# One decoder layer on one core: the attention pipeline's steps in another order on four engines

## The chip, the cores and the metric

The kernel runs on one core of a Trainium2 chip. The metric is the device time of one execution in microseconds. The profile is that of one execution on that core.

## The reference, cut to what matters

A decoder layer over x of 16 sequences of 128 rows and 256 columns. Three parts, each with a residual and a layer norm behind it: differential self-attention with rope and a group norm, a cross-attention to a context of 64 columns without a mask, and a mixture of experts.

```python
out = sdpa(q1, k1) - lam * sdpa(q2, k2)              # 16 heads, halves of 8 columns
y = out.transpose(0, 2, 1, 3).reshape(b, e, s)       # then a group norm, gamma, beta
x = _layernorm(x + y @ wo.T)
weights = softmax(einsum('bkgsd,bktd->bkgst', q, k) / scale)   # cross: 32 query, 8 key heads
x = _layernorm(x + einsum('bkgst,bktd->bkgsd', weights, v))
x = _layernorm(x + experts(x))                       # 8 routed (top 2) and 2 shared experts
```

## The kernel before, in words

The attention is a software pipeline over the 16 sequences b. Each engine runs a loop of 23 bodies, n from 0 to 22, and body n holds the steps of several sequences at once: those of b = n are the first (x turned, q and k projected, rope), those of n - 1 the self-attention's maxima, of n - 2 its exponentials, values and mix, of n - 3 the output projection and the first norm, of n - 4 the cross-attention, of n - 5 its mix, of n - 6 the second norm and x turned again, of n - 7 the router. `live(n - k)` asks whether that sequence exists. The order of the calls in each engine's `body` is the order on that engine; nothing reorders them, and engines meet only through semaphores.

Both attentions do the scores twice. `max_scores` (TensorE) fills a bank with q by k for one f of eight, and `largest` (VectorE) reduces it to each row's negated maximum, which goes into the stacked q as one more column; `restack` turns the stacked q with it, and `exp_scores` makes the scores again, turned, with the maximum taken off, for `exp` (ScalarE). For self-attention each `exp_scores` begins with a product of all 128 rows that adds the mask. The products of step f use the 32 rows of the array that begin at 32 x (f % 4). q and k are held as a high and a low float16 part: `q_high`, `k_high` on ScalarE, `q_low`, `k_low` on GpSimd; k's parts are turned by a transposing DMA that SyncE issues (`stack_k`, line 272). SyncE's own order of steps stays.

The eight PSUM banks are shared. `RINGS` lists who uses a bank (or a pair of banks) and in which order within a body; the second field is how many bodies the sequence lies back, the third is f. `Turns` makes TensorE wait for the reader of the use before. A is self-attention, C the cross-attention: am, cm are the banks of maxima, ae, ce those of exponentials; aqT, cqT the turned q, are, cre the turned q with its maximum; v, qk the projections, xT, yT, x2T turned inputs, out the output projection, rt the router, gm the mean over groups; apv, cpv the values, abk, cbk their back transposes.

Steps that the prediction follows: `rope_sum` (line 346, GpSimd) ends rope; `group_scale` (395 to 406) is six small operations on GpSimd that wait for `group_out` (757, VectorE) behind `group_mean` (1030, TensorE), and `group_norm` (415) applies them before `y_T` (1037). `stack_q` and `restack` are line 942, `back_T` 1023, `values_self` 999, `values_cross` 1013, `exp_scores` 979 (mask) and 985, `max_scores` 968, `largest` 707, `keep_warm` 1071 (products without use, in some bodies of the filling and the emptying). `v_in` (496, ScalarE) copies project_v's bank, in which x_T (908) comes next. `split_low` (227, VectorE) and `split_high` (218, ScalarE) split the shared experts' weights, half a piece in each of twelve bodies.

Of the kernel before, what the change touches and what calls it, by code (L numbers as in the profile page):

```python
# [65 lines left out]
LAST = B + 1  # L66
# [44 lines left out]
def build(nc, a, out):  # L111
    ctx = ExitStack()
    sems = ExitStack()
    with sems, ctx:
# [212 lines left out]
        def _(pool):  # L327
# [110 lines left out]
            def body(n):  # L438
# [9 lines left out]
                if live(n - 6):  # L448
                    power(C.mv, C, n - 6, C.s_mv)
                if live(n - 3):  # L450
                    cross_k_low(n - 3)
                if live(n - 6) and n - 6 < B - 1:
                    normalise(C.y, C.mv, C, n - 6, x2_ready)
# [19 lines left out]
        def _(act):  # L473
# [97 lines left out]
            def body(n):  # L571

                if live(n - 5):
                    ot_in(C, n - 5, 1)
# [3 lines left out]
                if live(n - 1):  # L578
                    q_high(n - 1)
                    k_high(n - 1)  # L580
# [5 lines left out]
                if live(n - 2):  # L586
                    exp(A, n - 2, 4)
                    exp(A, n - 2, 5)
                    exp(A, n - 2, 6)
                if live(n - 2):  # L590
                    exp(A, n - 2, 7)
                if live(n - 3):
                    cross_k_high(n - 3)
                if live(n - 2):
                    ot_in(A, n - 2, 0)
                    ot_in(A, n - 2, 1)
                if live(n - 4):
                    exp(C, n - 4, 0)
                    exp(C, n - 4, 1)
                if live(n - 1):  # L600
                    v_in(n - 1)
                if live(n - 4):
                    exp(C, n - 4, 2)
                    exp(C, n - 4, 3)
                if live(n - 6):
                    x2_high(n - 6)
                if live(n):
                    x_high(n)
                if live(n - 4):
                    exp(C, n - 4, 4)  # L610
                    exp(C, n - 4, 5)
                if live(n - 3):
                    cross_q_high(n - 3)
                if live(n - 4):
                    exp(C, n - 4, 6)
                    exp(C, n - 4, 7)
                if live(n - 3) and n < LAST:
# [3 lines left out]
                k, half = divmod(n - SHARED_HIGH, 2)  # L621
# [1299 lines left out]
```

## Time and profile before

| | us |
|---|---|
| median of 3 runs | 826.72 |
| fastest and slowest of them | 823.91, 830.41 |
| the profiled execution: first to last instruction | 822.2 |
| its TensorE, VectorE, ScalarE, GpSimd busy | 754.9, 520.6, 489.4, 310.4 |

The runs' times include what lies around the first and the last instruction; of the profiled execution its span is recorded. The attention ends shortly after 410 us, the rest is the experts.

### The profile page before, as it was taken

The page shows a single profiled execution, that of the slowest core. Times are in us where ns is not written, and L with a number is a line of the kernel's source. Part 1 is how long each engine was busy: PE and PEld are TensorE (multiplying, and loading weights), DVE is VectorE, ACT ScalarE, POOL GpSimd, SP SyncE. Part 2 cuts the span into 40 slices and gives each one's busy share as a digit, 9 for nine tenths or more (in the row PEclk, how much of TensorE's full clock was granted, in tenths as well). Part 3 has the DMA queues.
Part 4 walks back from the last instruction along what each step waited for, and adds up shares of the span by engine and source line. Part 5 has one row for each costly group of instructions (what it writes and reads, how often), then busy time and mean ns, then how long its engine had stood idle before and what let it go on. Part 6 is the DMA issues. An engine that isn't in the chain of part 4 may idle for free. (4 is left out here: it accounts for less than half of the span.)

```text
span 822.2 us, 19613 instructions
## 1 busy us (share of the span) xinstructions
PE 754.9 (92%) x7442; PEld 497.1 (60%) x7442; DVE 520.6 (63%) x1191; ACT 489.4 (60%) x914; POOL 310.4 (38%) x480
## 2 busy tenths in 40 slices
PE   6888999999999999998789899989999999999993
PEld 4454555555555555554546455667887878878652
DVE  3347688888888888875469775754444444444353
ACT  2345677777777877774345554545555556555343
POOL 3124345555555555554201871003232232232222
PEclk9998899999999999999999999999999999999997
DMA  4333121323132332100035774412332332323321
GB/s 126 92 78 47 33 46 47 78 48 78 46 80 46 78 47 47 28 14 14 2 107 162 232 247 149 162 56 40 52 46 47 47 49 50 47 46 46 66 96 64
DMA packets 72264, 59.38 MB, mean 72 GB/s; under 512 B 43248, under 2 KB 67056, under 8 KB 72176
## 3 DMA queue, kind: packets, MB, share of 16 engines
q1 hardware_dynamic: 65024, 48.79, 23.7%
q0 software_dynamic: 7152, 9.34, 6.9%
q8 instruction: 64, 1.05, 0.5%
q14 instruction: 24, 0.20, 0.1%
HBM read 31.04 MB, written 18.68 MB: 60 GB/s over the span
## 5 line engine op out<-in xcount | busy, mean ns | idle before, releaser
L1405 POOL DMA_INDIRECT acc<-y_sb,xin x39 | 60.5, 1552 | 216.5 <-ACT y_sb L1473 216.5
L1726 PE MATMUL ps<-wr,xr_hi 128*128 x624 | 129.3, 299 | 0.0
L1444 ACT ACTIVATE th<-ps 128x384 f32<-128x384 f32 (+1 forms) x118 | 58.0, 491 | 109.9 <-PE ps L1726 105.0
L1726 PE MATMUL ps<-xg_hi,wsh 128*128 128x512 f16 x320 | 102.7, 383 | 4.8 <-DVE xg_lo L1591 4.8
L707 DVE TENSOR_REDUCE a_qs<-ps 128x4 f16<-128x512 f32 x128 | 84.8, 688 | 18.1 <-PE ps L968 18.0
L707 DVE TENSOR_REDUCE c_qs<-ps 128x4 f16<-128x512 f32 x128 | 84.3, 694 | 16.2 <-PE ps L968 14.9
L1726 PE MATMUL ps<-wr,xr_lo 128*128 x312 | 93.4, 299 | 0.0
L551 ACT ACTIVATE a_pt<-ps 128x512 f32<-128x512 f32 x128 | 74.8, 596 | 26.0 <-PE ps L985 23.2
L1598 DVE SCALAR_TENSOR_TENSOR th<-th,ps 128x384 f32<-128x384 f32 (+1 forms) x118 | 65.3, 553 | 34.2 <-ACT th L1444 34.1
L551 ACT ACTIVATE c_pt<-ps 128x512 f32<-128x512 f32 x128 | 69.8, 602 | 18.2 <-PE ps L985 17.6
L1685 DVE COPY ht<-ps 128x512 f16<-128x512 f16 x39 | 16.6, 425 | 93.7 <-PE ps L1805 93.7
L1726 PE MATMUL ps<-wr,ht 128*128 x585 | 70.3, 273 | 0.9 <-issue 0.9
L1726 PEld LDWEIGHTS ps<-wr,xr_hi 128*128 128x128 f16 x624 | 59.4, 98 | 18.2
L1726 PEld LDWEIGHTS ps<-wr,ht 128*128 128x128 f16 x585 | 57.1, 98 | 8.0 <-issue 1.3
L1726 PE MATMUL ps<-xg_lo,wsh 128*128 128x512 f16 x160 | 61.2, 382 | 0.0
L1726 PE MATMUL ps<-wsh,ht_hi 128*128 128x256 f16 x320 | 54.7, 273 | 4.2 <-DVE ht_lo L1603 4.1
L1603 DVE TENSOR_TENSOR hs<-th,hs 128x384 f16<-128x384 f32 x78 | 38.4, 492 | 29.1 <-ACT hs L1449 29.1
L1726 PEld LDWEIGHTS ps<-xg_hi,wsh 128*128 128x128 f16 x320 | 31.6, 99 | 40.0 <-issue 5.9
L1449 ACT ACTIVATE hs<-th 128x384 f16<-128x384 f32 x78 | 36.6, 470 | 31.9 <-DVE th L1598 31.9
L979 PE MATMUL ps<-mask,id 128*128 128x512 f16 x128 | 50.7, 396 | 3.3 <-ACT a_qt L545 3.3
L985 PE MATMUL ps<-a_qt,a_kt 32*128 32x128 f16 x512 | 51.6, 221 | 0.0
L985 PEld LDWEIGHTS ps<-a_qt,a_kt 32*128 32x128 f16 x512 | 29.1, 94 | 33.3 <-issue 33.3
(207 smaller groups left out, 1689.8 us busy)
## 6 DMA issues: line engine op xcount, KB each, us to landing
wst<-in_wx SPq DMA_DIRECT2D x30, 640.0 KB, 4.7
xs<-zero SPq DMA_DIRECT2D x13, 387.0 KB, 4.6
xin<-xs SPq DMA_DIRECT2D x39, 129.0 KB, 2.1
acc<-x_row SPq DMA_DIRECT2D x4, 512.0 KB, 4.1
x_row<-acc SPq DMA_DIRECT2D x8, 256.0 KB, 5.0
out<-x_row SPq DMA_DIRECT2D x8, 256.0 KB, 2.1
x_row<-in_x SPq DMA_DIRECT2D x1, 1536.0 KB, 8.7
wst<-in_wqkvT SPq DMA_DIRECT2D x1, 768.0 KB, 5.0
```

The lines of the kernel that those rows point to most:

```text
L551: act.activation(t.pt[:, f, :, :].rearrange("p j n -> p (j n)"), score_bank(t, "e", b, f), ACT.Exp, scale=(E // HEADS if t is A else SD) * ...
L707: dve.tensor_reduce(t.qs[:].rearrange("p (c i) s -> p c i s", i=NI)[:, c:c + 4, f % 4, USED], score_bank(t, "m", b, f).rearrange("p (j n) ...
L979: pe.matmul(o.rearrange("p (j n) -> p j n", j=NI), id16[:], mask4[:].unsqueeze(1).to_broadcast([P, NI, P]), start=True, stop=False, skip_g ...
L985: ins = pe.matmul(o[:, j * P:(j + 1) * P], t.kt[r, b % 2, c, :], t.qt[r, c, :], start=t is C, stop=True, skip_group_check=t is A)
L1405: pool.indirect_dma_start(acc, bass.IndirectOffsetOnAxis(ap=row, axis=0), y_sb[:, n % 2, :], None, compute_op=ALU.add).then_inc(f_acc, 16)
L1444: act.activation(th[:, k % 2, 0:n], gate[:, k % 2, 0:n], ACT.Silu, scale=1.0 / WSCALE).then_inc(f_th, 1)
L1449: act.activation(dst, th[:, k % 2, 0:dst.shape[-1]], ACT.Copy).then_inc(f_hhi, 1)
L1598: dve.scalar_tensor_tensor(out=t, in0=t, scalar=1.0 / WSCALE, in1=up[:, k % 2, 0:n], op0=ALU.mult, op1=ALU.mult).then_inc(f_hid, 1)
L1603: dve.tensor_tensor(dst, th[:, k % 2, 0:dst.shape[-1]], hi, ALU.subtract).then_inc(f_hlo, 1)
L1685: dve.tensor_copy(ht[:, HALVES[1][0]:, :, :].rearrange("p j r n -> p (j r n)"), htp[1]).then_inc(f_hTin[1], 1)
L1726: ins = pe.matmul(o, l[x], r[y], start=(first and n == 0), stop=(last and n == m - 1), skip_group_check=not (first and last))
```

## The change

It alters the order of calls in the bodies of four engines and, with it, the order of banks in `RINGS`. No product, copy or transfer is added to a sequence or taken from it; only some `keep_warm` products of body 1 are more. Some steps change their body: q_high, k_high, q_low and k_low from n - 1 to n, the cross k's two parts from n - 3 to n - 2, the second half of the cross values from n - 4 to n - 5, the router from n - 7 to n - 6. The copy of the turned cross q, which VectorE made from body 17 on, is always ScalarE's.

TensorE's order in a full body, s for score steps with their f (eA exponentials of self-attention, mC maxima of cross-attention, and so on):

```text
before: eA0 mC2 eA1 mC3 route eA2 mC4 eA3 mC5 y_T stack_q(A) eA4 mC6 mC7 eA5 back_T(C,1)
        eA6 eA7 restack(C) out_project mA0 mA1 values_self(0) values_self(1) eC0 eC1 mA2 mA3
        project_v back_T(A,0) back_T(A,1) eC2 mA4 eC3 mA5 x2_T x_T mA6 eC4 eC5
        values_cross(0) eC6 eC7 mA7 project_qk stack_q(C) group_mean values_cross(1)
        restack(A) mC0 mC1 back_T(C,0)
after:  eA0 mC2 eA1 mC3 values_cross(1) eA2 mC4 eA3 mC5 stack_q(A) y_T eA4 mC6 eA5 mC7
        back_T(C,1) eA6 restack(C) eA7 mA0 mA1 out_project x2_T values_self(0) eC0 mA2 mA3
        eC1 values_self(1) eC2 mA4 project_v eC3 mA5 mA6 x_T back_T(A,0) back_T(A,1) eC4
        mA7 eC5 project_qk eC6 stack_q(C) values_cross(0) restack(A) group_mean eC7
        mC0 mC1 route back_T(C,0)
```

The diff, cut to its core (TensorE's calls are the list above):

```diff
--- before.py
+++ after.py
@@ -55,9 +55,10 @@
          ("ae", 2, 7), ("ce", 4, 0), ("ce", 4, 1), ("ce", 4, 2), ("ce", 4, 3), ("ce", 4, 4), ("ce", 4, 5),
          ("ce", 4, 6), ("ce", 4, 7))),
     (1, (("aqT", 1, 0), ("v", 1, 0), ("xT", 0, 0), ("qk", 0, 0), ("are", 1, 0))),
-    (1, (("rt", 7, 0), ("cre", 4, 0), ("x2T", 6, 0), ("cqT", 3, 0))),
+    (1, (("cre", 4, 0), ("x2T", 6, 0), ("cqT", 3, 0), ("rt", 6, 0))),
     (1, (("apv0", 2, 0), ("abk0", 2, 0), ("cpv0", 4, 0), ("cbk0", 4, 0))),
-    (1, (("yT", 3, 0), ("cbk1", 5, 0), ("out", 3, 0), ("apv1", 2, 0), ("abk1", 2, 0), ("gm", 2, 0), ("cpv1", 4, 0))),
+    (1, (("cpv1", 5, 0), ("yT", 3, 0), ("cbk1", 5, 0), ("out", 3, 0), ("apv1", 2, 0), ("abk1", 2, 0),
+         ("gm", 2, 0))),
 )
 ITERATIONS = B + 7
 WARM = 240
@@ -439,31 +440,30 @@
 
                 if live(n - 3):
...
@@ -439,31 +440,30 @@
 
                 if live(n - 3):
                     group_norm(n - 3)
-                if live(n - 1):
-                    q_low(n - 1)
-                if live(n - 4):
-                    cross_v(n - 4)
-                if live(n - 1):
-                    k_low(n - 1)
                 if live(n - 6):
                     power(C.mv, C, n - 6, C.s_mv)
-                if live(n - 3):
-                    cross_k_low(n - 3)
                 if live(n - 6) and n - 6 < B - 1:
                     normalise(C.y, C.mv, C, n - 6, x2_ready)
+                if live(n - 4):
+                    cross_v(n - 4)
                 if live(n - 5):
                     cross_add(n - 5)
                 if live(n - 3):
                     power(A.mv2, A, n - 3, A.s_mv2)
                     normalise(A.y2, A.mv2, A, n - 3, x1_ready)
                 if live(n - 2):
-                    mix_sub(n - 2)
+                    cross_k_low(n - 2)
                 if live(n - 3):
                     cross_q_low(n - 3)
                 if live(n - 2):
+                    mix_sub(n - 2)
+                if live(n):
+                    rope_sum(n)
+                if live(n - 2):
                     group_scale(n - 2)
                 if live(n):
-                    rope_sum(n)
+                    q_low(n)
+                    k_low(n)
 
             for n in range(ITERATIONS):
                 body(n)
@@ -570,14 +570,11 @@
 
             def body(n):
 
...
+                if live(n - 2):
+                    exp(A, n - 2, 0)
+                    exp(A, n - 2, 1)
                 if live(n - 5):
                     ot_in(C, n - 5, 1)
-                if live(n - 2):
-                    exp(A, n - 2, 0)
-                    exp(A, n - 2, 1)
-                if live(n - 1):
-                    q_high(n - 1)
-                    k_high(n - 1)
...
                 if live(n - 2):
                     exp(A, n - 2, 7)
-                if live(n - 3):
-                    cross_k_high(n - 3)
+                    cross_k_high(n - 2)
+                if live(n - 6):
+                    x2_high(n - 6)
                 if live(n - 2):
                     ot_in(A, n - 2, 0)
-                    ot_in(A, n - 2, 1)
                 if live(n - 4):
                     exp(C, n - 4, 0)
                     exp(C, n - 4, 1)
+                if live(n - 2):
+                    ot_in(A, n - 2, 1)
+                if live(n - 4):
+                    exp(C, n - 4, 2)
                 if live(n - 1):
                     v_in(n - 1)
                 if live(n - 4):
-                    exp(C, n - 4, 2)
                     exp(C, n - 4, 3)
...
                 if live(n - 1):
                     reqt_in(A, a_one, n - 1)
+                if live(n - 4):
+                    exp(C, n - 4, 7)
+                if live(n):
+                    q_high(n)
+                    k_high(n)
...
@@ -814,8 +815,15 @@
                 if live(n - 4):
                     largest(C, n - 4, 0)
                     largest(C, n - 4, 1)
+                k, half = divmod(n - SHARED_HIGH - 3, 2)
+                if 0 <= k < NSH * 3:
+                    split_low(dve, k, k, wsh[:, k // 3, k % 3, 1, :], wsh[:, k // 3, k % 3, 0, :], half)
+                if live(n - 4):
                     largest(C, n - 4, 2)
                     largest(C, n - 4, 3)
...
+                    largest(A, n - 1, 6)
                 if live(n):
                     x_low(n)
                 if live(n - 2):
-                    spread(A, A.y, A.bn, n - 2, A.s_y, A.s_bn)
-                if live(n - 1):
-                    largest(A, n - 1, 6)
-                if live(n - 2):
-                    moments(A, A.bn, A.mv, n - 2, A.s_bn, A.s_mv)
+                    mix_divide(n - 2)
+                    mix_lambda(n - 2)
                 if live(n - 1):
                     largest(A, n - 1, 7)
                 if live(n - 2):
-                    group_in_square(n - 2)
-                    group_in_mean(n - 2)
+                    mix_half(n - 2, 1)
+                    mix_half(n - 2, 0)
                 if live(n):
                     rope_free(n)
                     rope_second(n)
-                if live(n - 5):
-                    spread(C, C.y, C.bn, n - 5, C.s_y, C.s_bn)
-                if live(n - 2):
+                    rope_first(n)
+                    rope_straight(n)
+                if live(n - 2):
+                    spread(A, A.y, A.bn, n - 2, A.s_y, A.s_bn)
+                    moments(A, A.bn, A.mv, n - 2, A.s_bn, A.s_mv)
+                    group_in_square(n - 2)
+                    group_in_mean(n - 2)
                     group_out(n - 2)
-                if live(n):
-                    rope_first(n)
-                if live(n - 5):
-                    cross_moments(n - 5)
-                if live(n - 3) and n >= LAST:
-                    qm_in(C, c_one, n - 3)
-                if live(n):
-                    rope_straight(n)
 
...
```

## Rows read from the trace of the kernel before

**Rows 1.** The page: span, TensorE's busy share, granted clock in tenths over 40 slices.

```profile
span 822.2 us, 19613 instructions
...
PE 754.9 (92%) x7442; PEld 497.1 (60%) x7442; DVE 520.6 (63%) x1191; ACT 489.4 (60%) x914; POOL 310.4 (38%) x480
...
PEclk9998899999999999999999999999999999999997
```

**Rows 2.** Windows: stretch and length, busy us of each engine (instructions), clock, DMA.

```profile
100.09:354.95 254.86, 238.27 (x3146) 141.07 (x3147) 221.27 (x546) 199.90 (x381) 144.59 (x261) 1.00 0.26 54
...
206.18:227.39 21.21, 19.99 (x264) 11.86 (x264) 18.59 (x47) 16.78 (x33) 12.15 (x23) 1.00 0.19 45
```

**Rows 3.** Timeline of TensorE in one body: start us, us, work [idle before, releaser].

```profile
208.96 0.44 PE L1037 MATMUL ps<-id,a_yn 128*128 128x128 f32 x2
...
209.51 0.62 PE L942 MATMUL ps<-id,a_qs 128*128 128x128 f16 x8
...
211.34 0.63 PE L1023 MATMUL ps<-id,c_ot 128*128 128x128 f32 x4
...
211.80 0.38 PE L979 MATMUL ps<-mask,id 128*128 128x512 f16 x1
...
219.88 0.23 PE L968 MATMUL ps<-a_kt,a_qm 24*128 24x128 f16 x1 [0.37 <-DVE a_qs L707]
...
220.63 1.07 PE L1013 MATMUL ps<-c_pt,c_v 128*32 128x512 f32 x8 [0.17 <-DVE a_t L727]
...
224.66 1.07 PE L1013 MATMUL ps<-c_pt,c_v 128*32 128x512 f32 x8 [0.38 <-DVE a_g L757]
...
226.55 0.66 PE L1023 MATMUL ps<-id,c_ot 128*128 128x128 f32 x4
...
227.39 0.39 PE L979 MATMUL ps<-mask,id 128*128 128x512 f16 x1 [0.19 <-ACT a_qt L545]
```

**Rows 4.** Timeline of TensorE, the same body: groups of small products and their successors.

```profile
214.29 0.41 PE L968 MATMUL ps<-a_kt,a_qm 24*128 24x128 f16 x8
...
214.63 0.64 PE L999 MATMUL ps<-a_pt,a_v 128*32 128x256 f32 x8
...
216.49 0.24 PE L985 MATMUL ps<-c_qt,c_kt 32*128 32x128 f16 x2
...
216.86 0.28 PE L916 MATMUL ps<-wq_hi,a_xt_hi 128*128 128x256 f16 x1
```

**Rows 5.** Timeline of VectorE, a pair of reductions and a weight split.

```profile
211.11 1.29 DVE L707 TENSOR_REDUCE c_qs<-ps 128x4 f16<-128x512 f32 x2
...
352.12 0.79 DVE L227 SCALAR_TENSOR_TENSOR wsh<-wst,wsh 128x640 f16<-128x640 f32 x1
```

**Rows 6.** GpSimd: group scale, rope sum, norm, low half; group scale beside a split.

```profile
203.37 0.19 POOL L395 TENSOR_TENSOR a_gw<-a_g 128x1 f32<-128x1 f32 x1 [1.79 <-DVE a_g L757]
...
205.84 1.26 POOL L346 TENSOR_TENSOR a_rq<-a_rq,a_r 128x512 f32<-128x512 f32 x1
...
207.09 0.88 POOL L415 TENSOR_SCALAR a_yn<-a_y,a_gsc,a_gbi 128x128 f32<-128x128 f32 x2
...
208.78 0.67 POOL L351 TENSOR_TENSOR a_qs<-a_rq,a_qs 128x256 f16<-128x256 f32 x1 [0.82 <-ACT a_qs L504]
...
352.15 0.81 POOL L395 TENSOR_TENSOR a_gw<-a_g 128x1 f32<-128x1 f32 x1 [1.24 <-DVE a_g L757]
```

**Rows 7.** Tile a_kt from 100 to 350 us, and TensorE's one wait for it.

```profile
DMA to landing us min/median/max: 3.0/3.0/4.8
...
236.42 0.41 PE L968 MATMUL ps<-a_kt,a_qm 24*128 24x128 f16 x8 [0.85 <-issue]
```

**Rows 8.** Timeline of TensorE: ends of the pipeline's filling and of its emptying.

```profile
74.03 0.39 PE L979 MATMUL ps<-mask,id 128*128 128x512 f16 x1 [0.78 <-ACT a_qt L545]
...
100.09 0.39 PE L979 MATMUL ps<-mask,id 128*128 128x512 f16 x1 [0.19 <-ACT a_qt L545]
...
371.75 0.40 PE L968 MATMUL ps<-c_kt,c_qm 24*128 24x128 f16 x8 [0.96 <-DVE c_qm L696]
```

More of the change, by code:

```diff
@@ L577, in body @@
                     exp(A, n - 2, 1)
-                if live(n - 1):
-                    q_high(n - 1)
-                    k_high(n - 1)
+                if live(n - 5):
+                    ot_in(C, n - 5, 1)
                 if live(n - 2):
@@ L611, in body @@
                     exp(C, n - 4, 5)
+                    exp(C, n - 4, 6)
                 if live(n - 3):
-                    cross_q_high(n - 3)
-                if live(n - 4):
-                    exp(C, n - 4, 6)
-                    exp(C, n - 4, 7)
-                if live(n - 3) and n < LAST:
                     qm_in(C, c_one, n - 3)
@@ L834, in body @@
                     reqt_in(C, c_one, n - 4)
-                if live(n - 3):
-                    add_self(n - 3)
                 if live(n - 1):
@@ L840, in body @@
                 if live(n - 3):
+                    add_self(n - 3)
+                if live(n - 5):
+                    spread(C, C.y, C.bn, n - 5, C.s_y, C.s_bn)
+                if live(n - 3):
                     spread(A, A.y2, A.bn2, n - 3, A.s_add, A.s_bn2)
+                if live(n - 1):
+                    largest(A, n - 1, 2)
+                if live(n - 3):
                     moments(A, A.bn2, A.mv2, n - 3, A.s_bn2, A.s_mv2)
                 if live(n - 1):
-                    largest(A, n - 1, 2)
                     largest(A, n - 1, 3)
-                if live(n - 2):
-                    mix_divide(n - 2)
-                    mix_lambda(n - 2)
-                if live(n - 1):
                     largest(A, n - 1, 4)
-                if live(n - 2):
-                    mix_half(n - 2, 1)
-                    mix_half(n - 2, 0)
+                if live(n - 5):
+                    cross_moments(n - 5)
                 if n - 6 == B - 1:
@@ L892, in _ @@
                 body(n)
-                k, half = divmod(n - SHARED_HIGH - 2, 2)
-                if 0 <= k < NSH * 3:
-                    split_low(dve, k, k, wsh[:, k // 3, k % 3, 1, :], wsh[:, k // 3, k % 3, 0, :], half)
         @block.tensor
@@ L1086, in body @@
                     keep_warm(2)
-                if live(n - 7):
-                    route(n - 7)
+                if live(n - 5):
+                    values_cross(n - 5, 1)
                 if live(n - 2):
@@ L1154, in body @@
                     max_scores(A, n - 1, 4)
+                    project_v(n - 1)
                 if live(n - 4):
@@ L1189, in body @@
                     keep_warm(10, a_one)
+                if live(n - 4):
+                    values_cross(n - 4, 0)
+                if live(n - 1):
+                    restack(A, a_one, n - 1)
+                if 1 <= n < 3:
+                    keep_warm(16)
                 if live(n - 2):
                     group_mean(n - 2)
-                if n >= LAST and live(n - 3):
+                if live(n - 4):
+                    exp_scores(C, n - 4, 7)
+                if live(n - 3):
                     max_scores(C, n - 3, 0)
@@ L1196, in body @@
                     keep_warm(8)
-                if live(n - 4):
-                    values_cross(n - 4, 1)
-                if live(n - 1):
-                    restack(A, a_one, n - 1)
-                if 1 <= n < 3:
-                    keep_warm(16)
-                if live(n - 3) and n < LAST:
-                    max_scores(C, n - 3, 0)
-                    max_scores(C, n - 3, 1)
+                if live(n - 6):
+                    route(n - 6)
                 if live(n - 4):
```

87 lines of the change are left out of this document (42 added, 45 removed).

## The prediction

> **What bounds the kernel now.** I read the page first, for the whole: TensorE is busy for 92% of a span of 822.2 us, so a change that removes no product can gain only where TensorE waits, and in this stage that is what has to be found [rows 1]. The change touches only the attention pipeline, which ends shortly after 410 us; the expert stage behind it keeps its program, and I take it as shifted, not changed. The filled pipeline is the stretch from 100.09 to 354.95 us: 12 bodies in 254.86 us, so 21.24 us each, all at the full granted clock [rows 2]. In one of them (206.18 to 227.39) TensorE is busy 19.99 us, VectorE 18.59, ScalarE 16.78 and GpSimd 12.15 of 21.21 [rows 2]. No engine is full, and each body takes the same time to a few hundredths: that is the picture of a loop of waits through several engines, not of one engine's throughput.
>
> Next the timeline of TensorE in that body. Its visible waits are 0.37 us at 219.88 (a score bank, behind a VectorE reduction), 0.17 at 220.63, 0.38 at 224.66 and 0.19 at 227.39, together 1.11 [rows 3]. Each wait is longer than its bracket, because the pipeline drains first. The last transposes of a body start at 226.55 and the next step 0.84 us later; the same four transposes earlier in the body have their successor 0.46 us after their start (211.34, 211.80): the wait is 0.38, not 0.19 [rows 3]. So I add 0.2 to each of the four, 0.8. And y_T at 208.96 has its successor only at 209.51, at the end of q_low on GpSimd (208.78 plus 0.67), where two such transposes need 0.27: 0.28 more without any bracket [rows 3, 6]. The sum is 2.2 us, and TensorE's own pace is 21.2 - 2.2 = 19.0 us per body.
>
> What holds the loop together is GpSimd. Its group scale starts at 203.37 and keeps it until rope_sum can start at 205.84 (2.5 us), rope_sum takes 1.26, then group_norm; behind these come ScalarE's high halves, q_low at 208.78 and with it stack_q(A) on TensorE at 209.51 [rows 3, 6]. From the group scale's start to stack_q are 6.1 us, and everything VectorE does next (the copy of the turned q, y_low, the last cross reductions, and so on through the body to the mean that opens the next group scale) stands behind it in its strict order.
>
> **Part by part.** *Products.* Same products, so only neighbours count. Small products on different 32-row groups of the array run together: two steps take 0.34 us (214.29 to 214.63) and four steps 0.37 (216.49 to 216.86) [rows 4]. Both orders have six groups outside the masks; the new one gives max C 7 a mask's step to pair with, hangs max A 0 and 1 on the eighth mask, and leaves exp C 6 alone in a group. By these pitches the sum moves by less than 0.3 us either way; I take -0.2, for 18.8 us of pace.
>
> *TensorE's waits.* gmean's copy no longer stands ahead of values_cross 1, which moves to the next body behind exp/max 1, where scores were waiting anyway; restack(A) now has the mean, exp C 7, max C 0/1, the router and a back transpose behind it (some 1.3 us, where ScalarE's copy needs 1.1) instead of only the last two; mA 7 stands far behind its bank's reader. So the waits at 219.88, 224.66 and 227.39 go; the one at 220.63, where values_cross 0 waits for the mix, stays. The moved q_high, k_high, q_low and k_low run at the end of the body that made rope's sum, so stack_q(A) finds its q ready. New waits: x_T now follows project_v by only two small steps and shares its bank, so it waits for v_in, which on ScalarE stands behind two exponentials: worked through, 0.4 us, of which half is hidden by VectorE's backlog ahead of project_qk. And the mean, moved behind values_cross 0, waits for VectorE: rope's four steps now stand ahead of spread and moments.
>
> *The new loop*, once around, from y_T. Transposes and ScalarE's high part to y_low: 0.95. y_low 0.35. Then VectorE in order: ten reductions at 0.6 each (a pair is 1.29 with 0.69 for the last) 6.1 [rows 5]; cross divide and mix 0.9; copy of the turned cross q 0.6; add_self 0.35; two spreads and moments 0.85; x2_low and x_low 0.65; divide, lambda and two mixes 1.25; rope 1.25; spread, moments and the two ge 0.95; sum 12.9. A wait of 0.2 for the back transposes. The mean and its copy 0.55. GpSimd: group scale without rope's sum behind it 2.5, q_low and k_low 0.67 each, group_norm 0.88 [rows 6]; and 0.1 to reach y_T. That is 0.95 + 0.35 + 12.9 + 0.2 + 0.55 + 4.7 + 0.1 = 19.75 us. These are pitches read from the same body; the queue's small latencies are in some of them only, so I take 20.0. Its lower bound is TensorE's pace of 18.8, its upper the old 21.24. VectorE would be at 18.6 / 20.0 = 93%, hence no value nearer to 18.8.
>
> *The weight splits.* VectorE's split_low (0.79 to 0.82 us) moves from the body's end to between the second and third cross reduction, with the same count. What hides it: cross reductions 2 and 3, whose banks TensorE needs only after values_cross 1. But GpSimd's group scale of the previous body is still running there. At 352.12 and 352.15 such a split and a group-scale step met, and the step took 0.81 instead of 0.19 us [rows 5, 6]. It costs the loop between 0 and 0.6 us in the 12 bodies with a split, and the 0.2 inside my 20.0 is my share of it. The Trainium skill (SBUF — State Buffer, section "SBUF: two separate sides") says why: VectorE and GpSimd share a pair of SBUF ports, and a VectorE operation with two SBUF inputs holds it against a GpSimd operation that reads SBUF, for the whole instruction. By that rule every overlap costs up to a split's length; it is a rival below.
>
> *K and the DMA queue.* k_low falls behind the group scale on GpSimd and ends about 3.4 us into the next body, where max A 0 stands 4.1 us later on TensorE, and the transposing DMA lands after 3.0 (once 4.8, and TensorE waited 0.85 for it [rows 7]). SyncE's queue now issues the cross transposition right behind it, and cross_k_high on ScalarE needs its landing about 5 us later, with 1.2 for the issue and 3.0 to land: hidden by 0.6 us. If that cover went, ScalarE's ot_in and exponentials would stand behind it. The loads of shared weights and the zero rows follow both and collide with neither; cost 0.
>
> *Sum for the filled pipeline*: 12 x (21.24 - 20.0) = -14.9 us.
>
> *Filling and emptying.* Body 4 lasts 26.0 us (74.03 to 100.09) because the clock is at half level in it [rows 1, 8], after a thin stretch of waits at the end of body 3. There the new order has the same gaps and no filler, so I leave it; if it went, it is worth up to 5 us, and a second fall costs as much. In bodies 1 and 2 the earlier k saves some 1, filler products and the moved mean cost 1: 0. In the emptying pipeline, stack_q(C) is followed by max C 0 after a wait of 0.96 (371.75) for VectorE's copy [rows 8], in three bodies; values_cross 0 now fills it, and values_cross 1 fills waits behind reductions in the next body. I take -3, between 0 and -4.
>
> **Result**: -14.9 - 3 = -18 us. The profiled span of 822.2 goes to about 804; the median of the runs, 826.72, is 4.5 above the span and goes to 808.5.
>
> **Rivals.** *TensorE's pace decides.* If my loop is too pessimistic (ScalarE and VectorE catch up inside the body), a body takes 19.0 to 19.3: 12 x 2.1 + 3 = 28, giving 799. For: stack_q is far from waiting; against: VectorE would be at 97%. *The lock.* The split holds GpSimd in each body, 0.5 more than I count, and x_T's wait comes through whole, 0.2: 20.7 a body, -6.5 - 3, giving 817. *The loop closes elsewhere* and nothing is gained (the mean's wait on VectorE replaces all others): 21.2 a body, 824 with the emptying. *Slower: the transposing DMA.* SyncE now puts both transpositions back to back; if they share engines so that A's k needs 7 us instead of 3, max A 0 waits from the margin of 1.1 us on, 2.9 us a body; 20.0 + 2.9 = 22.9 a body, +20 - 3, giving 844. It decides from a landing of 5.4 us, where the gain of 1.25 a body is gone. Against it: one transposition keeps the DMA busy only some 2 us, and A's is issued first. *That the order does not do what it says* can be left out, since it is a written order.
>
> **Chances.** The loop at 20.0 (803 to 813): 0.50. TensorE's pace (797 to 803): 0.20. The lock (813 to 819): 0.12. No gain: 0.11. Slower: 0.07. A measurement of this kernel, with runs from 823.91 to 830.41, can tell about 1% from nothing. Faster by over 1% means below 818.5: 0.82; within 1%: 0.11; slower: 0.07. The range leaves out the slow case, and half of the no-gain case: 795 to 821.
>
> **What would show it.** Right: bodies of 19.7 to 20.3 us; no bracket at the step behind restack(A); the longest wait of TensorE at the mean (ge, VectorE) and at x_T (v_in); y_T starting right at group_norm's end. The first rival: VectorE's idle time under 1 us a body, TensorE's brackets gone. The lock: a group-scale step of 0.5 to 0.8 us in each body with a split. The slow case: max A 0 or an exponential released by the transposing DMA. Wrong as a whole if bodies 5 to 16 keep 21 us, or if the clock falls in one of them.

## The result: 1% faster, less than half of the forecast gain

| | before | after |
|---|---|---|
| median of 5 runs, us | 826.93 | 819.27 |
| fastest and slowest, us | 823.91, 830.41 | 818.07, 820.12 |
| span of the profiled execution, us | 822.2 | 815.9 |

The ratio is 0.9909 (95% interval 0.9881 to 0.9937). The forecast was -18 us; 7.7 came.

The stages of the pipeline, from the profiled execution of each (a body starts with the first mask; the tail is the time from body 17's start to the experts' first product):

| us | before | after | change | forecast |
|---|---|---|---|---|
| first instruction to body 2 | 33.30 | 34.63 | +1.3 | 0 |
| bodies 2, 3, 4 | 66.79 | 62.00 | -4.8 | 0 |
| bodies 5 to 16 | 254.86 | 248.74 | -6.1 | -14.9 |
| tail | 55.64 | 60.97 | +5.3 | -3 |
| experts | 411.6 | 409.6 | -2.0 | 0 |

Of the 6.1 us of bodies 5 to 16, 0.9 are not the order's: one body of before, the one with the wait of 0.85 in [rows 7], lasted 22.13 us. The bodies around it take 21.22 us before and 20.83 after.

The window view of after gives the 12 filled bodies, one of them, and the tail (columns as in [rows 2]); the last fence is the tail of before.

```profile
96.63:345.37 248.74, 237.21 (x3154) 135.59 (x3152) 226.84 (x545) 203.65 (x382) 149.69 (x261) 1.00 0.25 55
200.66:221.48 20.82, 19.91 (x266) 11.37 (x264) 19.14 (x47) 17.05 (x34) 12.74 (x22) 1.00 0.21 47
...
345.37:406.34 60.97, 53.00 (x525) 31.10 (x523) 30.59 (x84) 28.94 (x55) 24.34 (x46) 0.89 0.08 10
```

```profile
354.95:410.59 55.64, 47.54 (x522) 29.08 (x522) 31.32 (x84) 26.86 (x54) 22.90 (x44) 0.97 0.05 11
```

With the same 47 VectorE instructions a body holds 19.14 us of VectorE instead of 18.59, and GpSimd's 12.74 instead of 12.15 with one instruction less [rows 2]: instructions have become longer. In the tail the granted clock is 0.89 instead of 0.97. The page's clock row shows it (compare [rows 1]): two slices at 7 and 8 in the middle, where before had 9 throughout.

```profile
PEclk9797999999999999997899999999999999999998
```

TensorE's waits in after from 100 to 345 us (line of the waiting step, releaser, us in total, times, longest):

```profile
PE ps L1026 <- DVE a_ge L745: 6.1, 11, 0.6
PE ps L1033 <- POOL a_yn L416: 3.5, 11, 0.4
PE ps L981 <- ACT c_pt L551: 0.7, 1, 0.7
PE ps L1009 <- DVE a_t L728: 0.4, 1, 0.4
```

They are the two ends of the loop that the prediction wrote down: the mean over groups (L1026) waits for VectorE, y_T (L1033) for group_norm. The waits of [rows 3] are gone, but for one of 0.4 us ahead of the cross values, which the prediction had kept in every body. Around that loop in one body (TensorE's timeline first; then rows of single lines, with the shortest, median and longest time in ns and the starts in us, and one row of VectorE's timeline):

```profile
200.66 0.38 PE L975 MATMUL ps<-mask,id 128*128 128x512 f16 x1
...
205.22 0.44 PE L1033 MATMUL ps<-id,a_yn 128*128 128x128 f32 x2 [0.32 <-POOL a_yn L416]
...
220.18 0.38 PE L1026 MATMUL ps<-a_ge,grp 128*128 128x2 f32 x2 [0.54 <-DVE a_ge L745]
```

```profile
L403 POOL TENSOR_SCALAR a_gsc<-gam,a_gw x1: 1002/1002/1002, 201.4 to 201.4; 128x2 f32<-128x2 f32 x1
...
L228 DVE SCALAR_TENSOR_TENSOR wsh<-wst,wsh x1: 817/817/817, 201.4 to 201.4; 128x640 f16<-128x640 f32 x1
...
L347 POOL TENSOR_TENSOR a_rq<-a_rq,a_r x2: 1266/1268/1269, 198.0 to 218.8; 128x512 f32<-128x512 f32 x2
...
219.28 0.78 DVE L750 SCALAR_TENSOR_TENSOR a_ge<-a_mv 128x1 f32<-128x1 f32 x1
```

Two instructions of the loop are long. The group-scale step L403 starts with the weight split and takes 1.00 us. The square for the group mean (L750, 128 x 1 elements) starts at 219.28 beside rope_sum and ends at 220.06, when rope_sum (to 220.04) ends. In the kernel before the square stood where GpSimd idled ([rows 6], the idle 1.79 us ahead of the group scale), and it took 0.21. The group-scale step (there L402) was already held a little by the split's end: 0.50 us in the eleven bodies in which the two overlap, 0.31 in a body without a split:

```profile
202.04 0.21 DVE L749 SCALAR_TENSOR_TENSOR a_ge<-a_mv 128x1 f32<-128x1 f32 x1
...
204.22 0.82 DVE L227 SCALAR_TENSOR_TENSOR wsh<-wst,wsh 128x640 f16<-128x640 f32 x1
...
204.72 0.50 POOL L402 TENSOR_SCALAR a_gsc<-gam,a_gw 128x2 f32<-128x2 f32 x1
```

So against the old order the step grew by 0.50 and the square by 0.57.

### The profile page after: what moved, and what is told of

Its sections match the earlier page's. It is cut to its first block and busy times, and to the rows that moved or that the text cites. A ratio compares the mean times of both kernels' runs of the same rounds, so it can differ in the third digit from the quotient of the medians.

```text
span 815.9 us, 19613 instructions
## 1 busy us (share of the span) xinstructions
PE 757.2 (93%) x7442; PEld 492.4 (60%) x7442; DVE 527.4 (65%) x1189; ACT 495.1 (61%) x916; POOL 316.2 (39%) x480
## 5 line engine op out<-in xcount | busy, mean ns | idle before, releaser
L551 ACT ACTIVATE c_pt<-ps 128x512 f32<-128x512 f32 x128 | 73.0, 601 | 18.0 <-PE ps L981 18.0
```

Source lines behind the costliest of these rows:

```text
L551: act.activation(t.pt[:, f, :, :].rearrange("p j n -> p (j n)"), score_bank(t, "e", b, f), ACT.Exp, scale=(E // HEADS if t is A else SD) * ...
```

## The experiments

Each was timed beside the kernel before on the same chip, which gave 826.38 to 827.25 us. Ratios are to that kernel. A body's length is that of a full body with no stray wait in it.

### The two long instructions

**One tensor operand for the square.** The other two operands become scalars of each row; the arithmetic is the same.

```diff
-dve.scalar_tensor_tensor(out=A.ge[:, 1:2], in0=A.mv[:, 0:1], scalar=A.mv[:, 0:1],
-                         in1=A.mv[:, 1:2], op0=ALU.mult, op1=ALU.add)
+dve.tensor_scalar(A.ge[:, 1:2], A.mv[:, 0:1], A.mv[:, 0:1], A.mv[:, 1:2],
+                  ALU.mult, ALU.add)
```

> The changed order, with the one operation of group_in_square made with one tensor operand from SBUF and two per-row scalars in place of two tensor operands; same values. Lock theory: in the trace of the changed kernel that operation takes 0.78 us and ends together with rope_sum on GpSimd, where it took 0.21 in the old order; with one tensor operand it takes about 0.2 again, a body goes from 20.83 to about 20.3 us and the run from 819.3 to about 811. Rival (it is slow because the moments' result is late, or the body is closed by another loop): the body stays at 20.8 and the run at 819.

**The low parts left out.** This kernel computes other values: it leaves out the low parts of the shared experts' weights.

```diff
-split_low(dve, k, k, wsh[..., 1, :], wsh[..., 0, :], half)
+dve.memset(wsh[..., 1, <the half>], 0.0)
```

> The changed order, with the shared experts' low weight parts left out: VectorE writes zeros in their place with a memset that reads nothing. Lock theory: GpSimd's group-scale step of 1.00 us falls to 0.31, y_T comes 0.7 us earlier and the twelve bodies with a split take 20.1 us: about 811. Rival (the split's time on VectorE does not matter, since the loop is closed elsewhere): bodies at 20.8, 819. A rival in between: only the 0.8 us that VectorE saves matters; then the wait in front of the copy of the turned q grows and the group-scale step stays slow.

**Both.**

> Both edits together (low parts of the shared weights left out, the square with one tensor operand). If the two locks are the whole difference between the loop as summed beforehand (19.75 us) and the 20.83 measured, bodies of 19.5 to 19.8 us and a run near 804. If another loop closes first, bodies stay above 20.1.

| | median, us | ratio, 95% | undisturbed body | square | L403 |
|---|---|---|---|---|---|
| after | 819.27 | 0.9909, 0.9881 to 0.9937 | 20.83 | 0.78 | 1.00 |
| one operand | 815.90 | 0.9882, 0.9846 to 0.9918 | 20.33 | 0.27 | 1.00 |
| no split | 815.46 | 0.9882, 0.9810 to 0.9955 | 20.30 | 0.77 | 0.31 |
| both | 807.08 | 0.9786, 0.9714 to 0.9857 | 19.80 | 0.27 | 0.31 |

The timelines of the one-operand kernel, then of the one with both:

```profile
214.63 0.27 DVE L750 TENSOR_SCALAR a_ge<-a_mv 128x1 f32<-128x1 f32 x1
...
214.12 1.26 POOL L347 TENSOR_TENSOR a_rq<-a_rq,a_r 128x512 f32<-128x512 f32 x1 [0.53 <-DVE a_r L683]
...
217.03 1.00 POOL L403 TENSOR_SCALAR a_gsc<-gam,a_gw 128x2 f32<-128x2 f32 x1
```

```profile
195.00:214.80 19.80, 19.68 (x268) 11.31 (x266) 18.09 (x47) 16.91 (x33) 12.03 (x23) 1.00 0.21 48
...
214.71 0.27 DVE L750 TENSOR_SCALAR a_ge<-a_mv 128x1 f32<-128x1 f32 x1
...
217.11 0.31 POOL L403 TENSOR_SCALAR a_gsc<-gam,a_gw 128x2 f32<-128x2 f32 x1
...
219.33 0.88 POOL L416 TENSOR_SCALAR a_yn<-a_y,a_gsc,a_gbi 128x128 f32<-128x128 f32 x2
...
220.03 0.62 PE L942 MATMUL ps<-id,a_qs 128*128 128x128 f16 x8
...
220.48 0.39 PE L1037 MATMUL ps<-id,a_yn 128*128 128x128 f32 x2
```

Each extra length goes with its cause, and each is worth half a microsecond a body; together 1.03 of their 0.69 + 0.51 = 1.20. The rest is slack, because with both gone TensorE is busy for 19.68 of 19.80 us: group_norm ends at 220.21 and y_T starts at 220.48, behind TensorE's own earlier work. Each edit also takes away its own wait. With one operand only y_T's is left (first fence, 98 to 330 us), without the split only the mean's (second, 102 to 330 us), with both none:

```profile
PE ps L1033 <- POOL a_yn L416: 3.5, 11, 0.4
```

```profile
PE ps L1030 <- DVE a_ge L745: 6.1, 11, 0.6
```

The bodies came within 0.2 us of what was expected, the run times did not: about 811, 811 and 804 us were expected. The medians alone do not tell a single edit from the kernel after, since the intervals overlap; the bodies do. One place where runs differ is the stage ahead of body 2: it took 33.08 us in the profile of one operand, which ran in 810.19 us, and 39.18 in that without the split, which ran in 818.76.

**The square's gain in the old order.** The same edit in the kernel before.

> The old order with the square of the group statistics made with one tensor operand from SBUF. Lock theory: in the old order GpSimd has nothing running at that moment (the operation took 0.21 us), so nothing changes: bodies of 21.2 us, the time of the kernel before. Rival (the form of the operation is faster as such, wherever it stands): bodies shorter by some 0.1 us or more.

It gave 826.14 us (0.9997, 0.9954 to 1.0040) and 21.23 us a body, and the square took 0.26. The edit is worth nothing where the square meets no GpSimd work: the gain comes from the meeting, not from the form as such.

**Does a split with one SBUF input hold GpSimd too?** The subtraction of the high part is left out.

```diff
-split_low(dve, k, k, wsh[..., 1, :], wsh[..., 0, :], half)
+dve.tensor_scalar(wsh[..., 1, <the half>], wst[..., <the half>], WSCALE, None, ALU.mult)
```

> The changed order, where VectorE's split of the shared weights' low part reads one tensor from SBUF, not two: the subtraction of the high part is left out, the place and the output stay. Lock theory: the lock hangs on the second SBUF operand, so the group-scale step takes 0.31 us and bodies 20.1 to 20.3 us. Rival (any VectorE operation that reads the weights from SBUF holds GpSimd for its length): the step stays above 0.5 us and the bodies at 20.6 to 20.8.

It gave 817.90 us (0.9875, 0.9796 to 0.9955) and 20.44 us a body. It leaves out the subtraction, so its values differ.

```profile
202.69 0.48 DVE L823 TENSOR_SCALAR wsh<-wst 128x640 f16<-128x640 f32 x1
...
202.69 0.67 POOL L403 TENSOR_SCALAR a_gsc<-gam,a_gw 128x2 f32<-128x2 f32 x1
```

The expectation that the hold hangs on the second input missed. The step takes 0.67 here and 0.62 in most bodies, between 0.31 and 1.00, and ends 0.19 us after VectorE's instruction, as it does beside the long split (202.37 and 202.19 in after): it is held for less because that instruction is shorter. A second tensor input isn't needed for that. The memset of 0.33 us can't tell: it began 0.1 us behind the step (217.21 and 217.11 in the kernel with both edits), so GpSimd was first.

**The split elsewhere.** One operand, and the split behind the copy of the turned q instead of between the second and third cross reduction, so away from L403.

```diff
     largest(C, n - 4, 1)
-    split_low(...)
     largest(C, n - 4, 2)
...
     qm_in(A, a_one, n - 1)
+    split_low(...)
     y_low(n - 3)
```

> The changed order with the one-operand square, and the split of the shared weights' low part moved on VectorE from behind the second cross reduction to behind the copy of the turned q, where VectorE waited 0.39 us and GpSimd has left the loop (it normalises the cross output there). Lock theory: the group-scale step takes 0.31 again, y_low comes up to 0.4 us later, so bodies go from 20.33 to 20.05 us, and GpSimd's normalisation, which now meets the split, gets longer without effect. Rival: the split costs on VectorE what it no longer costs on GpSimd, bodies at 20.3 or more.

It gave 818.28 us (0.9891, 0.9855 to 0.9927) and 20.60 us a body, 0.3 more than with the split left in place. L403 took 0.31, but:

```profile
226.39 0.97 DVE L228 SCALAR_TENSOR_TENSOR wsh<-wst,wsh 128x640 f16<-128x640 f32 x1
227.29 0.41 DVE L763 TENSOR_TENSOR a_yt_lo<-ps,a_yt_hi 128x256 f16<-128x256 f32 x1
...
227.84 0.63 PE L1019 MATMUL ps<-id,c_ot 128*128 128x128 f32 x4 [0.75 <-DVE a_yt_lo L763]
```

The split now stands ahead of y_low, which is on VectorE's part of the loop, and back_T waits for y_low to free its bank. 0.69 us less on GpSimd were bought with 0.97 more on VectorE's part of the loop. The split itself is longer there than its 0.82: it ends at 227.36, with the norm of 1.24 us that GpSimd began at 226.13.

### What closed the old loop

The prediction had the old body held by GpSimd's way to stack_q(A). Here the old order stays, except that ScalarE makes q_high ahead of its second exponential, which puts q_low and stack_q's input earlier.

```diff
 if live(n - 2):
     exp(A, n - 2, 0)
-    exp(A, n - 2, 1)
 if live(n - 1):
     q_high(n - 1)
+if live(n - 2):
+    exp(A, n - 2, 1)
 if live(n - 1):
     k_high(n - 1)
```

> The old order with one exchange on ScalarE: q_high ahead of the second exponential of the self-attention (k_high behind it). It asks what closed the old loop. ScalarE theory: q_high waited behind two exponentials (208.08) although rope_sum had ended at 207.10, so q_low and stack_q(A), which y_T then no longer hides, come 0.3 us earlier: bodies of 20.9 to 21.0 us in place of 21.22. GpSimd theory, as in the prediction (group scale and rope_sum set the time of stack_q): 21.2 stays.

It gave 827.98 us (0.9997, 0.9959 to 1.0034) and 21.21 us a body. Waits of TensorE from 100 to 340 us:

```profile
PE ps L970 <- DVE a_qs L709: 4.3, 11, 0.6
PE ps L1015 <- DVE a_g L759: 4.2, 11, 0.4
PE ps L981 <- ACT a_pt L551: 2.7, 12, 0.3
```

The body stayed at 21.2, which is what the prediction's account asked for, but the run doesn't decide the matter. Counted from a body's first mask, q_low ended after 2.62 us instead of 3.27, yet stack_q(A) began after 3.34 instead of 3.33:

```profile
206.44 0.39 PE L981 MATMUL ps<-mask,id 128*128 128x512 f16 x1 [0.19 <-ACT a_qt L545]
...
208.85 0.39 PE L981 MATMUL ps<-mask,id 128*128 128x512 f16 x1 [0.21 <-ACT a_pt L551]
...
209.50 0.44 PE L1039 MATMUL ps<-id,a_yn 128*128 128x128 f32 x2
209.78 0.61 PE L944 MATMUL ps<-id,a_qs 128*128 128x128 f16 x8
```

The second exponential, now behind q_high, made TensorE wait 0.21 us, a wait that before doesn't have (third line of the fence of waits), and what q gained was given back there. So q_low no longer held stack_q and the body was no shorter, but stack_q itself never came earlier. What closes the old loop stays open.

### The emptying

**Fillers.** 36 products without use in bodies 18 and 19, between score steps, against the fall of the clock.

```diff
+if n in (LAST + 1, LAST + 2):
+    keep_warm(4, a_one)      # at three places, and (3, a_one) at two more
```

> The changed order with 18 filler products more in bodies 18 and 19 each, in the gaps between score steps. Clock theory: the emptying pipeline lost its 5 us because the granted clock fell four times there (once before); with the gaps filled it falls at most once and body 17 to the experts' start takes 57 us in place of 61: about 815.5. Rival (the order itself makes the emptying longer, the clock only follows): 60 us or more, 819 to 821.

**The eighth exponential early as well**, exp C 7 ahead of stack_q(C) on TensorE and ahead of the steps behind it on ScalarE, in bodies 18 and 19.

> The changed order with the fillers of x_tail, and in bodies 18 and 19 the eighth exponential of the cross-attention taken right behind the seventh on TensorE and ScalarE, as the old order had it. Order theory of the emptying: in the changed order this step stands behind the copy of the cross values, some 1 us a body; body 17 to the experts' start goes from x_tail's 58.0 to 56 us (the old order: 55.6). Rival (only the clock and the fillers decide there): it stays at 58.

**And values_cross 0 early as well**, behind the sixth product of scores.

> z_tail2 with values_cross 0 directly behind the sixth exponential step in bodies 18 and 19, as in the old order. Order theory: there it stood behind stack_q(C) and ten fillers, and started 5.1 us after the first exponential step where the old order needs 3.1; body 17 to the experts' start goes from 58.4 to 56.5 us. Rival (the last norms' chain of VectorE, GpSimd and ScalarE decides, whatever TensorE's order): 58 stays.

**The last values_cross 1 alone.** No fillers, and this one step goes back ahead of back_T(C,0), where it stood before.

```diff
-if live(n - 5):
+if live(n - 5) and n - 5 < B - 1:
     values_cross(n - 5, 1)
 ...
+if n - 4 == B - 1:
+    values_cross(n - 4, 1)
 if live(n - 4):
     back_T(C, n - 4, 0)
```

> The changed kernel with one edit: in the body that ends the last sequence, values_cross(1) is issued ahead of back_T(C,0), as in the kernel before. Tail here is the time from the start of body 17 to the experts' first matmul: 60.97 us in the changed kernel, 55.64 before. Theory (the last values_cross stands behind a matmul that waits for ScalarE's copy, and all of the experts hang on it): the tail falls by 1.5 to 2.5 us, to about 59 at the same clock, and the time to about 817. Rival (the emptying is long because the granted clock falls in it, whatever the order): the tail stays at 60 to 61 with the clock at half level for 10 us or more, or falls only as far as that stretch shortens.

**The old order of the emptying.** No added fillers; exp C 7 and values_cross 0 early, the last values_cross 1 ahead of back_T, x2_T and its copy behind the fourth score product, all in bodies 18 and 19 only (values_cross 1 in the last).

> The changed kernel with the old order in bodies 18 and 19 alone: exp C 7 early, values_cross(0) behind the sixth product of scores, x2_T and the fillers behind exp C 3, the last values_cross(1) ahead of back_T(C,0); bodies 2 to 17 as changed. Theory (the order of the emptying makes it long): tail 56 to 57 us, and the time 4 to 5 below the changed kernel's, about 815. Rival (the clock does): the tail is at 58 or above with the clock at half level for 10 us or more in it, and near 56 only if that stretch is under 7 us; the time stays within 2 us of the changed kernel's.

| | median, us | ratio, 95% | tail, us | in it at half level |
|---|---|---|---|---|
| after | 819.27 | 0.9909, 0.9881 to 0.9937 | 60.97 | 13.6 |
| fillers | 817.64 | 0.9909, 0.9880 to 0.9937 | 58.02 | 1.8 |
| and exp C 7 | 817.62 | 0.9881, 0.9819 to 0.9943 | 58.42 | 0 |
| and values_cross 0 | 819.66 | 0.9931, 0.9895 to 0.9967 | 58.33 | 0 |
| last values_cross 1 alone | 819.48 | 0.9927, 0.9898 to 0.9955 | 60.99 | 13.6 |
| old order of the emptying | 817.62 | 0.9896, 0.9861 to 0.9932 | 56.52 | 6.8 |

The tail's windows of the kernel with all three edits, of the single one, and of the old order:

```profile
346.52:404.85 58.33, 51.06 (x561) 31.19 (x559) 30.73 (x84) 28.95 (x55) 24.33 (x46) 1.00 0.07 10
```

```profile
347.14:408.13 60.99, 53.08 (x526) 30.84 (x523) 30.64 (x85) 28.98 (x55) 24.19 (x46) 0.89 0.06 10
```

```profile
346.05:402.57 56.52, 48.76 (x525) 28.88 (x523) 30.45 (x84) 28.57 (x55) 24.34 (x46) 0.94 0.06 10
```

The windows show two things. From before to after TensorE's busy time for the same products rose from 47.54 to 53.00 us, while its time without work stayed (8.10 and 7.97): its products took longer, at half level for 13.6 us instead of 3.4. But the old order's tail can fall to half level too. In the experiment with the earlier q, whose bodies 17 to 22 are those of before, it did so for 17.1 us:

```profile
354.27:413.10 58.83, 52.35 (x522) 31.64 (x522) 31.59 (x85) 26.87 (x54) 22.99 (x44) 0.85 0.05 10
```

Set side by side, with no filler added (tail in us, in brackets what of it is at half level):

| order of the tail | tails of the profiled executions |
|---|---|
| old | before 55.64 (3.4); one operand in it 55.87 (6.8); earlier q 58.83 (17.1); the last row above 56.52 (6.8); the same with one operand, below, 57.99 (10.2) |
| new | after 60.97 (13.6); one operand 61.05 (13.6); one input 61.09 (13.6); split moved 61.40 (13.6); values_cross 1 alone 60.99 (13.6); no split 59.52 (10.2); both 58.03 (10.2) |

The new order is at half level for 13.6 us in five of seven. More half level goes with a longer tail in either row. At about the same stretch the new order is still longer: by 2.1 us at 13.6 against the old one's 17.1, by 0 to 1.5 at 10.2. An estimate from these rows: halfway between its 57.99 at 10.2 and its 58.83 at 17.1 the old order would take some 58.4 us at 13.6, so of the 5.3 us up to 2.6 are the order's at an unchanged clock and the rest is the clock's. One profile of each kernel doesn't give more.

The kernels with fillers can't settle it. They kept the clock, but the fillers aren't free: the stretch of body 18 from values_cross 1 to back_T(C,1) takes 4.06 us with them and 3.31 without, that of body 19 3.84 and 3.10. That is 1.5 of the 1.8 us between 58.33 and 56.52. Nor does the run with the old order refute its own rival, the clock: its stretch of 6.8 us is under the 7 named there, and its time is 1.65 us below that of after, within the 2 named. Its time was expected at about 815 and missed that by 3: its profile also has a half-level slice in body 8 (0.9 us) and experts of 412.4 us instead of 409.6.

None of these moves by itself shortened the tail: 56 and 56.5 us were expected with exp C 7 and with values_cross 0 early, and about 59 with the last values_cross 1 moved. Why did this last move not help? The end of the last sequence on TensorE, first with values_cross 1 moved alone, then with fillers and exp C 7 and values_cross 0 early but values_cross 1 left, then with the old order:

```profile
398.17 0.39 PE L981 MATMUL ps<-c_qt,c_kt 32*128 32x128 f16 x4
...
399.45 1.07 PE L1009 MATMUL ps<-c_pt,c_v 128*32 128x512 f32 x8 [0.65 <-ACT c_pt L551]
```

```profile
395.62 0.63 PE L1021 MATMUL ps<-id,c_ot 128*128 128x128 f32 x4 [0.48 <-ACT c_ot L557]
396.18 1.06 PE L1011 MATMUL ps<-c_pt,c_v 128*32 128x512 f32 x8
```

```profile
392.30 0.41 PE L985 MATMUL ps<-c_qt,c_kt 32*128 32x128 f16 x8
...
393.90 1.06 PE L1013 MATMUL ps<-c_pt,c_v 128*32 128x512 f32 x8
```

Each of two waits covers the other: values_cross 1 needs the eighth exponential, and it stands behind back_T, which needs ScalarE's copy. Moved alone it waits for the exponential and starts 52.31 us after body 17's start, where it started after 52.30; in the old order it starts with no wait. From there to the experts it is 8.7 us in before, in after and in all three of these.

### Both gains together

**One operand and the split moved, with fillers and exp C 7.**

> One-operand square, split moved, emptying as in z_tail2: the full computation. Sum of the theories: bodies 20.05, emptying 56, so 819.3 - 9.4 - 5 = about 805 to 807; ratio to the kernel before 0.975.

819.77 us (0.9916, 0.9879 to 0.9953), where 805 to 807 were expected; bodies 20.49, tail 59.19: the moved split gave its gain back as above.

**One operand, with fillers, exp C 7 and values_cross 0.**

> The changed order with the one-operand square and the emptying of w_tail3: the full computation. Bodies 20.33 (-6.0 us against the changed order) and an emptying of 56.5 (-4.5): about 808 to 810, ratio 0.978 to 0.981. If the emptying does not answer: 813.

813.35 us (0.9840, 0.9744 to 0.9937), where 808 to 810 were expected; bodies 20.29 on the mean, but a tail of 63.02 with the clock at 0.90 in it: the same fillers as in the run with no fall didn't prevent the falls here.

**One operand, with the old order of the emptying.** The whole computation is done.

> The same emptying, with the square in VectorE's group mean written with one tensor operand (the other two are scalars of each row). If both gains hold and add up: bodies 5 to 16 at 20.3 us each, tail 56 to 57, time 808 to 811. If the emptying's length goes by the clock alone: tail 58 to 61, time 813 to 816, as the one-operand form gave by itself.

809.03 us (806.52 to 812.26; 0.9786, 0.9729 to 0.9843): 2.1% below before and 10.2 us below after, inside the 808 to 811 expected of the sum. Bodies 5 to 16 take 20.22 us on the mean. The tail of 57.99, with the clock at 0.91 in it, is longer than the 56 to 57 expected, so part of the agreement in the time is luck.

## Why the prediction was right in direction and wrong in size

**The loop: right in its course, wrong in its sum.** It was to run from y_T over VectorE to the mean and over GpSimd back, and the two waits stand exactly there; y_T starts 0.05 us after group_norm's end, and the mask that used to wait for restack(A)'s copy has no bracket. (The step right behind restack(A) is the mean itself, which waits 0.54; as worded, that sign missed.) The sum of 19.75 us priced every instruction at its length in the old order. Two of them meet another engine's instruction for longer in the new one, for 0.50 and 0.57 us more, and 19.75 + 1.07 = 20.82 is the body that was measured.

*The weight splits* was the step that failed first: it saw the group-scale step beside the split and counted 0.2 us of "between 0 and 0.6", where 0.50 came on top of the 0.19 that the old order's 2.5 us of group scale already held, and taking the split away gave 0.53 a body. Even the 0.2 was the same quarter microsecond between 19.75 and 20.0 that was also given to the queue's latencies. The second term that failed is the square for the mean, which stood in the sum at its old length with no price for rope_sum beside it. The rival "the lock" had the place, with 0.5 for the split, though its sign, a step of 0.5 to 0.8 us, was passed by the 1.00; that its 20.7 a body is close to 20.83 is in part luck, since it had 0.2 for x_T's wait, which didn't come, and nothing for the square.

In the trace the split held the step, and rope_sum the square. By the Trainium skill (SBUF — State Buffer, section "SBUF: two separate sides") whichever starts first, a GpSimd operation or a VectorE operation in a two-port mode or with two SBUF inputs (the latter only against a GpSimd operation that reads SBUF), has the shared ports for its whole instruction. The prediction applied that in one direction only. The trace agrees with the other one too: rope_sum, started first, held the square for 0.57 us, and the prediction had put the square directly behind rope's VectorE steps in its own sum. The one-input split, which still held GpSimd for 0.36 us, would be the page's other case, a VectorE operation in a two-port mode; that it took 0.48 us for the elements for which two inputs took 0.82 is all that a run here shows of that.

**TensorE's pace: wrong by 0.8 us.** The prediction added 0.2 us of draining to each of four waits and came to 19.0. With both meetings gone TensorE has no wait left and still needs 19.80. The row of the old body had said as much: busy for 19.99 of 21.21 us leaves 1.22, not 2.2 [rows 2]. The brackets, 1.11, and the 0.28 ahead of stack_q give 21.21 - 1.39 = 19.82, so the drain wasn't time to be had. How much of the 19.80 is due to the products' new neighbours, for which the prediction took -0.2, no run separates. So -14.9 us was nearly everything that the order could give (12 x 1.41 = 16.9), and the rival "TensorE's pace decides" at 799 was out of reach.

**The old loop: open.** The prediction put it on GpSimd. The one run on it took q_low off stack_q's way and gave the time back to an exponential, at the same 21.2 us. This didn't enter the sum, which was made from the new loop, except as its upper end.

**x_T's wait** of 0.4 us has no row among the waits. **K behind the transposing DMA** cost nothing in a usual body, as forecast: the landing took 3.2 us at the median, 5.0 once, and there TensorE stood for 0.2 us ahead of the first product on that k (104.79). The slow rival, which decides from a landing of 5.4 on, didn't come.

**Filling: 0 forecast, -3.5 came.** Start and bodies 2 to 4: +1.3 and -4.8. The half-level stretch of body 4 stayed as forecast, but body 2 is 2.0 us shorter and body 4 2.2. The earlier q and k were counted at 1 us against 1 us of fillers. Which edit gives it wasn't tested. The +1.3 of the start says little: five experiments run the same program as after up to body 17, and their starts took 32.94 to 38.47 us, with more or less of it at half level; the three profiles with the old order took 32.88 to 33.30. So the start is often longer than the one profile of after shows, and why stays open.

**Emptying: -3 forecast, +5.3 came.** The prediction looked only at the wait of 0.96 us that values_cross 0 was to fill, and at waits behind reductions. TensorE's idle time in the tail hardly changed, 8.10 to 7.97 us, so the -3 didn't come: other waits took the place of the filled ones. It left out the other half of that move: the values and the last exponential stand later on the path to the experts, with x2_T ahead of them. And it named a fall of the clock only in the filling; in the emptying it stood at nothing, where 13.6 us instead of 3.4 were at half level. By the tails side by side up to 2.6 us are the order's and the rest the clock's. Why the same tail is at half level for none of its 58.33 us in one kernel and for 12.9 of its 63.02 in another stays open.

**The experts** were 2.0 us shorter in the profiled execution; before had one more half-level slice, at 412.8, and was at half level for its last 10.1 us where after was for its last 7.1. No edit stands behind it.

## What to carry to other kernels

When an order is changed, price each step of the new loop beside its new neighbours: list for each VectorE and GpSimd instruction on the loop what the other engine runs at that moment, in both directions, even for an instruction of one element per row. When the same edit runs through a pipeline's filled and emptying bodies, work the emptying out as a path of its own, and look at the granted clock in it before reading its length as waits; two waits that cover each other must be taken away together. An experiment that moves a step ahead of another must be read for what the other now makes wait. Here the brackets of the waits, and one gap without a bracket, were all the time that could be had; nothing should be added to them without a run that shows it, and an engine's busy time in the same window bounds what waits can give back.

## What the runs showed of the hardware

- A VectorE operation of 128 x 1 elements on two SBUF operands took 0.78 us instead of 0.21 when GpSimd's 1.26 us tensor operation was under way, and ended with it. With one tensor operand and two per-row scalars it took 0.27 beside the same operation.
- GpSimd's 128 x 2 operation took 1.00 us when it began with a VectorE operation of 0.82 (two inputs), 0.67 with one of 0.48 (one input, float32 to float16), and 0.31 when it began 0.1 us ahead of a memset of 0.33.
- VectorE's 128 x 640 split of 0.82 us took 0.97 beside a GpSimd norm of 1.24 that had begun 0.26 us earlier, and ended with it.
- The granted clock fell to half level in the emptying while TensorE was busy for 53.0 of 60.97 us. With 36 products more it was 0.98 to 1.00 over the tail in four kernels, while in a fifth with the same 36 it was 0.90.
